# Attention scores by query in four single banks, maxima mostly over 512 columns, and a new order of TensorE's work

## The chip, the cores and the metric

One core of one Trainium2 chip runs the whole program. The metric is the device time of one execution in microseconds (us), the median over runs. The profile is of one execution; its span runs from the first instruction to the last.

## The reference

The reference is a small network over x of 16 x 1024 tokens with 256 features: window attention, a mixture of 16 experts, full attention, and the experts again, each behind a layer norm and with a residual. The change is in the full attention alone, which for 16 sequences of 1024 tokens and 16 heads of 16 features computes

```
scores = einsum('bhqd,bhkd->bhqk', q, k) * d ** (-0.5)
attn = softmax(scores, axis=-1) * (s / sqrt(s - 1))
out = einsum('bhqk,bhkd->bhqd', attn, v) * s ** (-0.5)
y = x + transposed(out) @ w_o.T * hid ** (-0.5)
```

## The kernel before

The stages run one after another: window attention, routing, experts, projection to q, k and v, the full attention (`attention_stage`), routing, experts. The full attention treats two heads of one sequence at a time, a pair `pp`; there are 128 pairs, 8 to a sequence. All engines have their own instruction list, in which the 128 pairs follow each other, and meet by semaphores.

For each pair the scores are computed twice. **Scores by query** (`scores_by_query`, L1893 to L1902) put 128 queries on the partitions and 512 keys on the columns: VectorE only takes each query's maximum from them (`maximum`, L1836 to L1844). There are 16 tiles to a pair: 8 blocks of 128 queries (`qt`), each with two halves of the keys (`h`), and a tile holds both heads (`a`). A tile is two matmuls, one for each head, on rows 0 to 47 and 64 to 111 of the array, so that two of different heads can run beside each other; a tile is then one reduce over 128 x 1024. Two tiles have buffers, `psM[0]` and `psM[1]`, of two banks each. When a pair's 16 tiles are reduced, VectorE joins the two halves into `mx` (L1843), TensorE transposes `mx` (`max_rows`, L1917 to L1919), ScalarE negates it into `nm` (`take_max`, L1792 to L1795), GpSimd splits it into a high and a low part (`split_max`, L1733 to L1743), and SyncE copies these by four DMAs into two more rows of `Q` for each head (`load_max`, L1628 to L1636).

**Scores by key** (`scores_by_key`, L1921 to L1928; `keys` in the order below) put 128 keys on the partitions and 512 queries on the columns, 32 matmuls to a pair (units `u`, with the head alternating), and with the two more rows of `Q` they come with the maximum taken off. The first of a pair waits until the four DMAs have landed:

```python
if u == 0:
    pe.wait_ge(max_loaded[j], (turn + 1) * 64)
```

ScalarE takes the exponential of each (`exps`, L1801) into `P`. The units go through three banks of `psE` in turn, which they share with an output projection (user "out") and the transposed maxima (user "max"): where these stand among the units is set by `OUT_AT` and `MAX_AT`, and ScalarE does `scale_y` (L1812) ahead of unit `OUT_AT`, `take_max` ahead of unit `MAX_AT`, and `take_values` (L1807), which empties the values' bank, ahead of unit `VALUES_AT`. **Values** (`values`, L1930 to L1941) are 16 matmuls for each of 8 blocks of keys; those of a pair from the fourth block on run in the next pair's time (`last_values`). From pair 9 on each pair also has one **output projection** of six matmuls (`output`, L1980), of a token tile of an earlier sequence; ScalarE scales it (`scale_y`), GpSimd adds x to it (`add_x`, L1763 to L1767), SyncE stores it.

TensorE's order within a pair is written out by hand (L1993 to L2001). Scores by query run ahead of scores by key by `LEAD` of the 8 query blocks plus one pair: `ahead` says which pair's tile is due. VectorE does its maxima in the same order, with the reciprocal of the softmax sums (`invert`, L1849) at place `INVERT_AT`. GpSimd's list for a pair is:

```python
if has_out(pp):
    add_x(u, ub, n)          # waits for this pair's scale_y
if there(pp + 1):
    split_max(pp + 1, ...)   # waits for this pair's take_max
if has_turned(pp):
    split_out(...)           # prepares a later output projection
```

SyncE's list for a pair is: loads of q, k and v for three pairs on, the store of the values, `load_max(pp + 1)`, the store of the inverses, and the output's store and loads.

Of the kernel before, what the change touches and what calls it, by code (L numbers as in the profile page):

```python
# [7 lines left out]
AX_X = mybir.AxisListType.X  # L8
# [36 lines left out]
def after(eng, sem, value):  # L45

    if isinstance(value, int) and value <= 0:
        return
    eng.wait_ge(sem, value)
# [1429 lines left out]
def attention_stage(nc, T, stage, x, qk, v, ot, rd, woT, out):  # L1479
# [7 lines left out]
    NP = B * PB  # L1487
    KC = S // 128
    QROW, MROW = 48, 50
# [9 lines left out]
    with ExitStack() as ctx:  # L1499
        sb, ps, sem = tools(nc, ctx, stage)  # L1500
        Q = [sb(f"q{j}", [128, S], F32R) for j in range(4)]
        K = [sb(f"k{j}", [128, S], F32R) for j in range(4)]
        V = [sb(f"v{j}", [128, 2, 2, KC // 2, HD + 1], F32) for j in range(4)]
        P = sb("p", [128, 4 * KC, 512], F32)
        best = [sb(f"best{s}", [128, 2, 2, KC], F32) for s in range(2)]
# [15 lines left out]
        w_raw = sb("w_raw", [128, 2, D], F32)  # L1521
        w_hi = sb("w_hi", [128, 2, D], F32R)
        w_lo = sb("w_lo", [128, 2, D], F32R)
        psM = [ps(f"psM{s}", [128, 2, 512]) for s in range(2)]
        psE = ps("psE", [128, 3, 512])
        psO = ps("psO", [128, 512])

# [8 lines left out]
        m_done, m_taken, mx_ready, mT_done = sem("m_done"), sem("m_taken"), sem("mx_ready"), sem("mT_done")  # L1536
# [12 lines left out]

        LEAD = 5
        OUT_AT, MAX_AT, VALUES_AT, INVERT_AT = 17, 20, 15, 12

        IN_TURN = [user for u in range(NU) for user in (["out"] if u == OUT_AT else ["max"] if u == MAX_AT else []) + [u]]

# [8 lines left out]
        def there(p, end=NP):  # L1565

            return not (isinstance(p, int) and p >= end)

        def first(p):

            return isinstance(p, int) and p <= 0

        def batches(pair):

            for b in range(B):
                for pb in range(PB):
                    pair(b * PB + pb, pb, b)

        def ahead(pp, pb, i):

            return (pp + 1, (pb + 1) % 4, i + LEAD) if i < KC - LEAD else (pp + 2, (pb + 2) % 4, i + LEAD - KC)

        def turn_of(pp, pb, b, n):

            return b * 2 + (pb + n) // 4
# [247 lines left out]

        @block.vector
        def _(dve):
            def maximum(mp, j, qt, h):  # L1836

                dve.wait_ge(m_done, 16 * mp + 2 * qt + h + 1)
                nc.vector.reduce_max(best[j % 2][:, h, :, qt], psM[h][:], AX_X).then_inc(m_taken, 1)  # L1839
                if qt == KC - 1 and h == 1:  # L1840
                    dve.wait_ge(m_taken, 16 * mp + 16)
                    after(dve, mT_done, mp - 1)
                    nc.vector.tensor_tensor(mx[j % 2][:], best[j % 2][:, 0].rearrange("p a q -> p (a q)"),  # L1843
                                            best[j % 2][:, 1].rearrange("p a q -> p (a q)"), ALU.max).then_inc(mx_ready, 1)  # L1844

            def invert(p):

                dve.wait_ge(sums_moved, 16 * (p + 1))
                nc.vector.reciprocal(sums[p % 2][:], sums[p % 2][:]).then_inc(rden_ready, 1)  # L1849

            def divide_end(m):

                span = slice(256 * m, 256 * m + 256)
                dve.wait_ge(end_loaded[m], 32)
                nc.vector.reciprocal(end_den[:, span], end_den[:, span]).then_inc(end_rden_ready, 1)
                dve.wait_ge(end_rden_ready, m + 1)
                nc.vector.tensor_tensor(end_raw[:, span], end_raw[:, span], end_den[:, span], ALU.mult).then_inc(end_oT_ready, 1)

            for j in range(4):
                nc.vector.memset(K[j][32:64, :].bitcast(F32), 1.0).then_inc(ones_ready[0], 1)  # L1860
            nc.vector.memset(psO[:], 0.0).then_inc(values_clear, 1)
            for m in range(2 * (KC + LEAD)):
                maximum(m // 16, m // 16, m % 16 // 2, m % 2)
            dve.wait_ge(w_hi_ready, 1)
            nc.vector.tensor_tensor(w_lo[:], w_raw[:], w_hi[:].bitcast(F32), ALU.subtract).then_inc(w_ready, 1)

            def pair(pp, pb, b):
                for i in range(KC):
                    mp, j, qt = ahead(pp, pb, i)
                    for h in range(2):  # L1870
                        if there(mp):
                            maximum(mp, j, qt, h)
                        if 2 * i + h == INVERT_AT and not first(pp):
                            invert(pp - 1)
            batches(pair)
            divide_end(0)
            for m in range(4):
                if m < 3:
                    divide_end(m + 1)
                span = slice(256 * m, 256 * m + 256)  # L1880
                dve.wait_ge(end_hi_ready, m + 1)
                nc.vector.tensor_tensor(oT_lo[:, 1, span], end_raw[:, span], oT_hi[:, 1, span].bitcast(F32),
                                        ALU.subtract).then_inc(end_lo_ready, 1)
            for n in range(PB):
                dve.wait_ge(wo_done, PB * (B - 1) + n + 1)
                dve.wait_ge(x_loaded[n], 16 * B)
                dve.wait_ge(y_stored[n], 16 * (B - 1))
                nc.vector.scalar_tensor_tensor(out=Y[n][:], in0=psE[:, (n + 1) % 3, 0:256], scalar=OUT_SCALE, in1=X[n][:],
                                               op0=ALU.mult, op1=ALU.add).then_inc(end_y_ready, 1)

        @block.tensor
        def _(pe):
            def scores_by_query(mp, j, turn, qt, h, lead=0):  # L1893

                if qt == 0 and h == 0:
                    pe.wait_ge(qk_loaded[j], (turn + 1) * 192)
                after(pe, m_taken, 16 * mp + 2 * qt + h - 1)
                for a in (lead, 1 - lead):
                    r = slice(64 * a, 64 * a + QROW)
                    last = nc.tensor.matmul(psM[h][:, a, :], Q[j][r, 128 * qt:128 * qt + 128], K[j][r, 512 * h:512 * h + 512],  # L1900
                                            start=True, stop=True)
                last.then_inc(m_done, 1)  # L1902

            def wait_for_bank(pp, user):

# [46 lines left out]
                three_pass(nc, bank[:, 0:256], [(oT_hi[:, k, tok], oT_lo[:, k, tok], w_hi[:, k, :], w_lo[:, k, :])  # L1952
                                                for k in range(2)]).then_inc(wo_done, 1)

            for m in range(2 * (KC + LEAD)):
                scores_by_query(m // 16, m // 16, 0, m % 16 // 2, m % 2)
                if m == 20:
                    max_rows(0, 0, psE[:, 2, :])
            pe.wait_ge(nm_ready, 1)
            pe.wait_ge(values_clear, 1)  # L1960

            def pair(pp, pb, b):
                def query(m, u):

                    mp, mj, qt = ahead(pp, pb, m // 2)
                    if there(mp):
                        scores_by_query(mp, mj, turn_of(pp, pb, b, 1 if m // 2 < KC - LEAD else 2), qt, m % 2,
                                        u % 2)

                def keys(u, end=0):  # L1970

                    for each in range(u, max(u + 1, end)):
                        scores_by_key(pp, pb % 4, turn_of(pp, pb, b, 0), each)

                def last_values(kc, heads=(0, 1)):

                    if not first(pp):
                        values(pp - 1, (pb - 1) % 4, kc, heads)

                def output():  # L1980

                    if has_out(pp):
                        wait_for_bank(pp, "out")
                        u, (ub, n) = out_unit(pp, pb, b)
                        project_out(ub, n, bank(pp, "out"))

                def next_max_rows():

                    if there(pp + 1):
                        wait_for_bank(pp, "max")  # L1990
                        max_rows(pp + 1, (pb + 1) % 4, bank(pp, "max"))

                query(0, 0), keys(0), last_values(3), keys(1), query(1, 2), keys(2, 4), query(2, 4)  # L1993
                last_values(4), keys(4), query(3, 5), keys(5, 7), last_values(5)
                keys(7), query(4, 8), keys(8), query(5, 9), keys(9), last_values(6)
                keys(10), query(6, 11), keys(11, 13), last_values(7, (0,)), keys(13), query(7, 14), keys(14)
                last_values(7, (1,)), query(8, 15), keys(15, 17), output(), query(9, 17), keys(17, 19), query(10, 19)
                keys(19), values(pp, pb % 4, 0, (0,)), next_max_rows(), keys(20), query(11, 21), keys(21, 23), query(12, 23)
                keys(23), values(pp, pb % 4, 0, (1,)), keys(24, 26), query(13, 26), keys(26), values(pp, pb % 4, 1)
                keys(27, 29), query(14, 29), keys(29), query(15, 30), values(pp, pb % 4, 2)  # L2000
                keys(30, 32)  # L2001
            batches(pair)
            for kc in range(3, KC):
                values(NP - 1, (NP - 1) % 4, kc)
            pe.wait_ge(p_ready, NU * NP)
# [52 lines left out]
```

## Time and profile before

| what | us |
|---|---|
| median of 3 runs | 5650.0 |
| lowest and highest of the runs | 5646.15 and 5653.04 |
| span of the profiled execution | 5641.2 |
| the full attention in it, from its first scores by query | 2014 to 4630 |

The profiled execution's own time is not listed beside its span; the median of the runs lies 8.8 us above the span. Of the span, TensorE's matmuls are busy 94%, VectorE 78%, ScalarE 64%, GpSimd 28%. PE is TensorE's matmuls, PEld its weight loads, DVE VectorE, ACT ScalarE, POOL GpSimd, SP SyncE. A matmul's end is modelled, so that its start is what one reads; two that run beside each other on different rows of the array overlap in the rows.

### The profile page before, as it was taken

What the parts mean: (1) busy time and instruction counts of PE and PEld (TensorE: products, weight loads), DVE (VectorE), ACT (ScalarE), POOL (GpSimd) and SP (SyncE); (2) the same over time, 40 slices, a digit from 0 to 9 for tenths busy, and PEclk for the clock granted to TensorE, in tenths of its full rate; (3) what the DMA queues carried; (4) which work ended last, traced back from release to release, by engine and by line L of the source; (5) the groups of instructions that cost most, each with busy time, mean ns of one, the idle gap of its engine ahead of it and who ended that gap; (6) DMA issues with size and microseconds to landing.
All of it is one profiled execution on the core that took longest, in us unless ns stands there. A gap on an engine that the chain in (4) does not pass through costs nothing. (4 is left out here: it accounts for less than half of the span.)

```text
span 5641.2 us, 132881 instructions
## 1 busy us (share of the span) xinstructions
PE 5325.6 (94%) x49324; PEld 3599.8 (64%) x49324; DVE 4401.3 (78%) x7256; ACT 3596.1 (64%) x6690; POOL 1567.1 (28%) x2072
## 2 busy tenths in 40 slices
PE   7999667999989989999999999999999996799999
PEld 6777556999988844444444444444444444699998
DVE  7888686555547779999999999999999977655554
ACT  5777553333325558888888888888888885333332
POOL 4565454333320001111111111111111115433332
PEclk9999879999999979999999999999999998999999
DMA  2222392222218942233333233232333324222221
GB/s 75 78 78 83 118 291 72 90 87 87 88 64 315 332 123 76 82 89 86 87 86 90 85 88 87 87 86 82 90 88 88 86 70 128 81 90 87 88 87 48
DMA packets 460813, 581.96 MB, mean 103 GB/s; under 512 B 89426, under 2 KB 339676, under 8 KB 454248
## 3 DMA queue, kind: packets, MB, share of 16 engines
q1 hardware_dynamic: 434696, 510.71, 29.3%
q0 software_dynamic: 24576, 64.56, 3.5%
q8 instruction: 264, 4.33, 0.3%
q10 hardware_dynamic: 1120, 1.07, 0.1%
q14 instruction: 157, 1.29, 0.1%
HBM read 372.15 MB, written 220.19 MB: 105 GB/s over the span
## 5 line engine op out<-in xcount | busy, mean ns | idle before, releaser
L1839 DVE TENSOR_REDUCE at_best<-at_psM 128x2 f32<-128x1024 f32 x2048 | 2380.5, 1216 | 213.9 <-PE at_psM L1900 213.6
L1801 ACT ACTIVATE at_p<-at_psE 128x512 f32<-128x512 f32 x4096 | 2146.3, 600 | 384.7 <-PE at_psE L1927 382.5
L1927 PE MATMUL at_psE<-at_q,at_k 50*128 50x512 f32 x4096 | 1315.7, 444 | 1.5 <-ACT at_p L1801 0.5
L1900 PE MATMUL at_psM<-at_k,at_q 48*128 48x512 f32 x4096 | 1132.2, 439 | 26.5 <-DMA at_k<-scratch_qk 16.4
L1937 PE MATMUL at_psO<-at_p,at_v 128*17 128x256 f32 x16384 | 1133.6, 383 | 0.0
L1927 PEld LDWEIGHTS at_psE<-at_q,at_k 50*128 50x128 f32 x4096 | 621.5, 185 | 543.3 <-ACT at_p L1801 470.6
L1122 ACT ACTIVATE e_h_hi<-e_psH 128x512 fp32r<-128x512 f32 x512 | 306.4, 598 | 919.4 <-PE e_psH L90 776.9
L1196 DVE SCALAR_TENSOR_TENSOR e_h_lo<-e_psH,e_h_hi 128x512 fp32r<-128x512 f32 x512 | 354.0, 691 | 601.2 <-ACT e_h_hi L1122 536.9
L1937 PEld LDWEIGHTS at_psO<-at_p,at_v 128*17 128x17 f32 x16384 | 351.3, 96 | 589.6 <-issue 235.2
L1900 PEld LDWEIGHTS at_psM<-at_k,at_q 48*128 48x128 f32 x4096 | 520.6, 187 | 157.3 <-DVE at_best L1839 110.7
L90 PE MATMUL e_psE<-e_w_hi,e_h_hi 128*128 128x256 f32 x2048 | 582.4, 284 | 0.0
L90 PE MATMUL e_psE<-e_w_hi,e_h_lo 128*128 128x256 f32 x2048 | 579.6, 283 | 0.0
L90 PE MATMUL e_psE<-e_w_lo,e_h_hi 128*128 128x256 f32 x2048 | 579.2, 283 | 0.0
L1767 POOL TENSOR_TENSOR at_y<-at_y,at_x 128x256 f32<-128x256 f32 x120 | 88.1, 734 | 1347.2 <-ACT at_y L1812 1347.2
L90 PE MATMUL e_psH<-e_xhi,e_w_hi 128*128 128x512 f32 x1024 | 407.0, 397 | 4.7 <-DVE e_xlo L1163 4.7
L90 PE MATMUL e_psH<-e_xlo,e_w_hi 128*128 128x512 f32 x1024 | 406.2, 397 | 0.0
L90 PEld LDWEIGHTS e_psE<-e_w_hi,e_h_hi 128*128 128x128 f32 x2048 | 391.2, 191 | 20.1 <-DVE e_h_lo L1196 0.6
L90 PEld LDWEIGHTS e_psE<-e_w_lo,e_h_hi 128*128 128x128 f32 x2048 | 391.3, 191 | 17.4
L90 PE MATMUL e_psH<-e_xhi,e_w_lo 128*128 128x512 f32 x1024 | 399.8, 390 | 0.0
L90 PEld LDWEIGHTS e_psE<-e_w_hi,e_h_lo 128*128 128x128 f32 x2048 | 391.0, 191 | 0.0
L258 POOL COPY a_pt<-a_pc 32x512 f32<-32x512 f32 x384 | 236.1, 615 | 114.7 <-PE a_psO L541 32.7
L1074 POOL DMA_INDIRECT out_x<-e_y,e_index x124 | 128.2, 1034 | 362.9 <-DVE e_y L1176 333.2
(208 smaller groups left out, 8166.1 us busy)
## 6 DMA issues: line engine op xcount, KB each, us to landing
e_w_raw<-in_w SPq DMA_DIRECT2D x64, 1024.0 KB
at_q<-scratch_qk SPq DMA_DIRECT2D x768, 64.0 KB, 2.3
at_k<-scratch_qk SPq DMA_DIRECT2D x756, 64.0 KB, 2.3
scratch_qk<-cp_qkh SPq DMA_DIRECT2D x64, 512.0 KB
scratch_qk<-cp_qkl SPq DMA_DIRECT2D x64, 512.0 KB
scratch_ot<-at_oT SPq DMA_DIRECT2D x128, 256.0 KB, 2.5
scratch_v<-cp_va SPq DMA_DIRECT2D x32, 544.0 KB
at_v<-scratch_v SPq DMA_DIRECT2D x126, 136.0 KB, 2.6
```

What stands on the lines that cost most here:

```text
L90: last = nc.tensor.matmul(out, a, b, start=start and n == 0, stop=stop and n == len(products) - 1, **kw)
L258: nc.gpsimd.tensor_copy(PT[b][r, :, r], PC[b][r, :, :]).then_inc(pt_ready, 1)
L1074: nc.gpsimd.indirect_dma_start(x, bass.IndirectOffsetOnAxis(ap=index[q][:, t:t + 1], axis=0), Y[s][:, t, :], None, bounds_check=N - 1, oob ...
L1122: nc.scalar.activation(h_hi[f % 2][:], psH[f % 2][:, 0:G], ACT.Relu).then_inc(h_hi_ready, 1)
L1196: nc.vector.scalar_tensor_tensor(out=h_lo[f % 2][:], in0=psH[f % 2][:, 0:G], scalar=0.0, in1=h_hi[f % 2][:].bitcast(F32), op0=ALU.max, op1 ...
L1767: nc.gpsimd.tensor_tensor(Y[n][:], Y[n][:], X[n][:], ALU.add).then_inc(y_ready, 1)
L1801: nc.scalar.activation(P[:, u, :], bank(pp, u), ACT.Exp, scale=HD ** -0.5).then_inc(p_ready, 1)
L1839: nc.vector.reduce_max(best[j % 2][:, h, :, qt], psM[h][:], AX_X).then_inc(m_taken, 1)
L1900: last = nc.tensor.matmul(psM[h][:, a, :], Q[j][r, 128 * qt:128 * qt + 128], K[j][r, 512 * h:512 * h + 512], start=True, stop=True)
L1927: nc.tensor.matmul(bank(pp, u), K[j][r, 128 * kc:128 * kc + 128], Q[j][r, 512 * half:512 * half + 512], start=True, stop=True).then_inc(e_ ...
L1937: last = nc.tensor.matmul(psO[32 * q:32 * q + HD + 1, 256 * a:256 * a + 256], V[j][:, kc // 4, a, kc % 4, :], P[:, 4 * kc + 2 * (q // 2) + ...
```

## The change

`psM` becomes one tile of four banks, each written and given back by itself. A tile's two heads are issued one at a time (`k`), which of them first is said by `FIRST_HEAD`; tiles alternate between banks 0, 1 and 2, 3. In 13 of the 16 tiles of a pair VectorE reduces each head's 512 columns by itself and frees that bank; in the three of `WHOLE` it reduces both heads at once, as before. `LEAD` is now 8 of 16 tiles (four query blocks; it was five). TensorE's order is new: single heads of scores by query stand between scores by key, and values are split by head at other places. `OUT_AT` moves from 17 to 24, `MAX_AT` from 20 to 19, `VALUES_AT` from 15 to 16, `INVERT_AT` from 12 to 10. The lists of GpSimd and SyncE are as they were.

```diff
@@ -1521,7 +1521,7 @@
         w_raw = sb("w_raw", [128, 2, D], F32)
         w_hi = sb("w_hi", [128, 2, D], F32R)
         w_lo = sb("w_lo", [128, 2, D], F32R)
-        psM = [ps(f"psM{s}", [128, 2, 512]) for s in range(2)]
+        psM = ps("psM", [128, 4, 512])
         psE = ps("psE", [128, 3, 512])
         psO = ps("psO", [128, 512])
@@ -1549,8 +1549,22 @@
-        LEAD = 5
-        OUT_AT, MAX_AT, VALUES_AT, INVERT_AT = 17, 20, 15, 12
+        NT = 2 * KC
+        LEAD = 8
+        OUT_AT, MAX_AT, VALUES_AT, INVERT_AT = 24, 19, 16, 10
+        FIRST_HEAD = (1, 1, 1, 1, 1, 1, 1, 1, 1, 1, 1, 1, 1, 1, 1, 0)
+        WHOLE = (8, 11, 13)
+        def maxima_by(tile, k):
+            return sum(1 if t in WHOLE else 2 for t in range(tile)) + (1 if tile in WHOLE else k + 1)
+        MAXIMA = maxima_by(NT - 1, 1)
+        def head_and_bank(tile, k):
+            head = FIRST_HEAD[tile] ^ k
+            return head, 2 * (tile % 2) + (head if tile in WHOLE else k)
         IN_TURN = [user for u in range(NU) for user in (["out"] if u == OUT_AT else ["max"] if u == MAX_AT else []) + [u]]
@@ -1576,9 +1590,9 @@
                 for pb in range(PB):
                     pair(b * PB + pb, pb, b)
-        def ahead(pp, pb, i):
-
-            return (pp + 1, (pb + 1) % 4, i + LEAD) if i < KC - LEAD else (pp + 2, (pb + 2) % 4, i + LEAD - KC)
+        def ahead(pp, pb, t):
+            return (pp + 1, (pb + 1) % 4, t + LEAD) if t < NT - LEAD else (pp + 2, (pb + 2) % 4, t + LEAD - NT)
         def turn_of(pp, pb, b, n):
@@ -1833,12 +1847,19 @@
         @block.vector
         def _(dve):
-            def maximum(mp, j, qt, h):
-
-                dve.wait_ge(m_done, 16 * mp + 2 * qt + h + 1)
-                nc.vector.reduce_max(best[j % 2][:, h, :, qt], psM[h][:], AX_X).then_inc(m_taken, 1)
-                if qt == KC - 1 and h == 1:
-                    dve.wait_ge(m_taken, 16 * mp + 16)
+            def maximum(mp, j, tile):
+                qt, h = tile // 2, tile % 2
+                if tile in WHOLE:
+                    dve.wait_ge(m_done, 2 * NT * mp + 2 * tile + 2)
+                    nc.vector.reduce_max(best[j % 2][:, h, :, qt], psM[:, 2 * h:2 * h + 2, :], AX_X).then_inc(m_taken, 1)
+                else:
+                    for k in range(2):
+                        a, bank = head_and_bank(tile, k)
+                        dve.wait_ge(m_done, 2 * NT * mp + 2 * tile + k + 1)
+                        nc.vector.reduce_max(best[j % 2][:, h, a:a + 1, qt], psM[:, bank:bank + 1, :], AX_X).then_inc(m_taken, 1)
+                if tile == NT - 1:
+                    dve.wait_ge(m_taken, MAXIMA * (mp + 1))
                     after(dve, mT_done, mp - 1)
                     nc.vector.tensor_tensor(mx[j % 2][:], best[j % 2][:, 0].rearrange("p a q -> p (a q)"),
                                             best[j % 2][:, 1].rearrange("p a q -> p (a q)"), ALU.max).then_inc(mx_ready, 1)
@@ -1859,19 +1880,18 @@
             for j in range(4):
                 nc.vector.memset(K[j][32:64, :].bitcast(F32), 1.0).then_inc(ones_ready[0], 1)
             nc.vector.memset(psO[:], 0.0).then_inc(values_clear, 1)
-            for m in range(2 * (KC + LEAD)):
-                maximum(m // 16, m // 16, m % 16 // 2, m % 2)
+            for m in range(NT + LEAD):
+                maximum(m // NT, m // NT, m % NT)
             dve.wait_ge(w_hi_ready, 1)
             nc.vector.tensor_tensor(w_lo[:], w_raw[:], w_hi[:].bitcast(F32), ALU.subtract).then_inc(w_ready, 1)
             def pair(pp, pb, b):
-                for i in range(KC):
-                    mp, j, qt = ahead(pp, pb, i)
-                    for h in range(2):
-                        if there(mp):
-                            maximum(mp, j, qt, h)
-                        if 2 * i + h == INVERT_AT and not first(pp):
-                            invert(pp - 1)
+                for t in range(NT):
+                    mp, j, tile = ahead(pp, pb, t)
+                    if there(mp):
+                        maximum(mp, j, tile)
+                    if t == INVERT_AT and not first(pp):
+                        invert(pp - 1)
             batches(pair)
             divide_end(0)
             for m in range(4):
@@ -1890,16 +1910,17 @@
         @block.tensor
         def _(pe):
-            def scores_by_query(mp, j, turn, qt, h, lead=0):
-
-                if qt == 0 and h == 0:
+            def scores_by_query(mp, j, turn, tile, k):
+                qt, h = tile // 2, tile % 2
+                a, bank = head_and_bank(tile, k)
+                if tile == 0 and k == 0:
                     pe.wait_ge(qk_loaded[j], (turn + 1) * 192)
-                after(pe, m_taken, 16 * mp + 2 * qt + h - 1)
-                for a in (lead, 1 - lead):
-                    r = slice(64 * a, 64 * a + QROW)
-                    last = nc.tensor.matmul(psM[h][:, a, :], Q[j][r, 128 * qt:128 * qt + 128], K[j][r, 512 * h:512 * h + 512],
-                                            start=True, stop=True)
-                last.then_inc(m_done, 1)
+                before = (tile - 2) % NT
+                after(pe, m_taken, MAXIMA * (mp - (tile < 2)) + maxima_by(before, bank - 2 * h))
+                r = slice(64 * a, 64 * a + QROW)
+                nc.tensor.matmul(psM[:, bank, :], Q[j][r, 128 * qt:128 * qt + 128], K[j][r, 512 * h:512 * h + 512],
+                                 start=True, stop=True).then_inc(m_done, 1)
             def wait_for_bank(pp, user):
@@ -1952,20 +1973,21 @@
                 three_pass(nc, bank[:, 0:256], [(oT_hi[:, k, tok], oT_lo[:, k, tok], w_hi[:, k, :], w_lo[:, k, :])
                                                 for k in range(2)]).then_inc(wo_done, 1)
-            for m in range(2 * (KC + LEAD)):
-                scores_by_query(m // 16, m // 16, 0, m % 16 // 2, m % 2)
+            for m in range(NT + LEAD):
+                for k in range(2):
+                    scores_by_query(m // NT, m // NT, 0, m % NT, k)
                 if m == 20:
                     max_rows(0, 0, psE[:, 2, :])
             pe.wait_ge(nm_ready, 1)
             pe.wait_ge(values_clear, 1)
             def pair(pp, pb, b):
-                def query(m, u):
-
-                    mp, mj, qt = ahead(pp, pb, m // 2)
+                def query(t, halves=(0, 1)):
+                    mp, mj, tile = ahead(pp, pb, t)
                     if there(mp):
-                        scores_by_query(mp, mj, turn_of(pp, pb, b, 1 if m // 2 < KC - LEAD else 2), qt, m % 2,
-                                        u % 2)
+                        for k in halves:
+                            scores_by_query(mp, mj, turn_of(pp, pb, b, 1 if t < NT - LEAD else 2), tile, k)
                 def keys(u, end=0):
@@ -1990,16 +2012,19 @@
                         wait_for_bank(pp, "max")
                         max_rows(pp + 1, (pb + 1) % 4, bank(pp, "max"))
-                query(0, 0), keys(0), last_values(3), keys(1), query(1, 2), keys(2, 4), query(2, 4)
-                last_values(4), keys(4), query(3, 5), keys(5, 7), last_values(5)
-                keys(7), query(4, 8), keys(8), query(5, 9), keys(9), last_values(6)
-                keys(10), query(6, 11), keys(11, 13), last_values(7, (0,)), keys(13), query(7, 14), keys(14)
-                last_values(7, (1,)), query(8, 15), keys(15, 17), output(), query(9, 17), keys(17, 19), query(10, 19)
-                keys(19), values(pp, pb % 4, 0, (0,)), next_max_rows(), keys(20), query(11, 21), keys(21, 23), query(12, 23)
-                keys(23), values(pp, pb % 4, 0, (1,)), keys(24, 26), query(13, 26), keys(26), values(pp, pb % 4, 1)
-                keys(27, 29), query(14, 29), keys(29), query(15, 30), values(pp, pb % 4, 2)
-                keys(30, 32)
+                last_values(2, (1,)), last_values(3, (0,)), keys(0), query(0, (0,)), keys(1), query(0, (1,))
+                query(1, (0,)), keys(2), last_values(3, (1,)), last_values(4, (0,)), query(1, (1,)), keys(3, 5)
+                query(2, (0,)), keys(5), query(2, (1,)), last_values(4, (1,)), last_values(5, (0,)), query(3), keys(6)
+                query(4, (0,)), keys(7, 9), last_values(5, (1,)), last_values(6, (0,)), keys(9), query(4, (1,))
+                keys(10), query(5), keys(11), last_values(6, (1,)), keys(12), query(6), keys(13), last_values(7, (0,))
+                keys(14, 16), query(7), last_values(7, (1,)), keys(16), query(8), keys(17, 19), query(9, (0,))
+                values(pp, pb % 4, 0), next_max_rows(), keys(19), query(9, (1,)), keys(20), query(10, (0,)), keys(21)
+                query(10, (1,)), values(pp, pb % 4, 1, (0,)), keys(22), query(11, (0,)), keys(23), query(11, (1,))
+                output(), query(12, (0,)), keys(24, 26), query(12, (1,)), keys(26), query(13, (0,))
+                values(pp, pb % 4, 1, (1,)), query(13, (1,)), keys(27, 29), query(14, (0,))
+                values(pp, pb % 4, 2, (0,)), query(14, (1,)), keys(29, 31), query(15), keys(31)
             batches(pair)
+            values(NP - 1, (NP - 1) % 4, 2, (1,))
             for kc in range(3, KC):
                 values(NP - 1, (NP - 1) % 4, kc)
             pe.wait_ge(p_ready, NU * NP)
```

## Rows read from the trace of the kernel before

**Rows 1.** The page: the span.
```profile
span 5641.2 us, 132881 instructions
```

**Rows 2.** Windows of the attention: us, busy us of each engine, TensorE's granted clock.
```profile
2060.00:4600.00 2540.00, 2538.06 (x24665) 1232.66 (x24664) 2330.38 (x2236) 2170.77 (x4339) 395.41 (x724) 1.00 0.30 86
```

**Rows 3.** TensorE's timeline of one pair: start, length, instructions (merged where alike).
```profile
2999.55 0.63 PE L1937 MATMUL at_psO<-at_p,at_v 128*17 128x256 f32 x8
3000.11 0.28 PE L1919 MATMUL at_psE<-ident,at_mx 128*16 128x128 f32 x1
3000.33 0.50 PE L1927 MATMUL at_psE<-at_q,at_k 50*128 50x512 f32 x1
...
3002.05 0.63 PE L1937 MATMUL at_psO<-at_p,at_v 128*17 128x256 f32 x8
...
3006.61 0.50 PE L1927 MATMUL at_psE<-at_q,at_k 50*128 50x512 f32 x2
...
3007.51 1.06 PE L1937 MATMUL at_psO<-at_p,at_v 128*17 128x256 f32 x16
3008.50 0.50 PE L1927 MATMUL at_psE<-at_q,at_k 50*128 50x512 f32 x1
...
3009.64 1.06 PE L1937 MATMUL at_psO<-at_p,at_v 128*17 128x256 f32 x16
```

**Rows 4.** VectorE's timeline of the same pair, from its start to the next's.
```profile
2998.97 4.62 DVE L1839 TENSOR_REDUCE at_best<-at_psM 128x2 f32<-128x1024 f32 x4 [0.16 <-PE at_psM L1900]
3003.51 0.24 DVE L1849 RECIPROCAL at_sums<-at_sums 128x16 f32<-128x16 f32 x1
...
3019.41 4.62 DVE L1839 TENSOR_REDUCE at_best<-at_psM 128x2 f32<-128x1024 f32 x4 [0.16 <-PE at_psM L1900]
```

**Rows 5.** VectorE by line and form, whole program: count, busy us, mean ns, idle before.
```profile
L440 DVE TENSOR_REDUCE a_mx<-a_psS 128x16 f32<-128x512 f32 x128 | 83.3, 651 | 7.3 <-PE a_psS L528 7.3
...
L1843 DVE TENSOR_TENSOR at_mx<-at_best 128x16 f32<-128x16 f32 x128 | 22.5, 176 | 4.4
```

**Rows 6.** ScalarE's timeline in the same pair.
```profile
3015.17 2.56 ACT L1801 ACTIVATE at_p<-at_psE 128x512 f32<-128x512 f32 x5 [0.54 <-PE at_psE L1927]
3017.58 0.63 ACT L1807 ACTIVATE at_oT<-at_psO 128x512 f32<-128x512 f32 x1
```

**Rows 7.** All engines from one output projection to the next scores by key.
```profile
3017.97 0.39 PE L90 MATMUL at_psE<-at_w_hi,at_oT_hi 128*128 128x256 f32 x1
...
3018.87 0.50 PE L1900 MATMUL at_psM<-at_k,at_q 48*128 48x512 f32 x2
...
3019.04 0.43 ACT L1812 ACTIVATE at_y<-at_psE 128x256 f32<-128x256 f32 x1
...
3019.65 0.74 POOL L1767 TENSOR_TENSOR at_y<-at_y,at_x 128x256 f32<-128x256 f32 x1 [15.48 <-ACT at_y L1812]
...
3021.53 0.28 POOL L1741 CAST at_nm_hi<-at_nm 16x128 fp32r<-16x128 f32 x1 [1.14 <-ACT at_nm L1795]
...
3024.46 0.63 SPq L1636 DMA_DIRECT2D at_q<-at_nm_lo  x1
...
3027.62 0.40 PE L1927 MATMUL at_psE<-at_q,at_k 50*128 50x512 f32 x1
```

**Rows 8.** SyncE's timeline: a small DMA, then one whose issue waits for it.
```profile
3046.02 0.57 SPq L1665 DMA_DIRECT2D scratch_rd<-at_sums  x1
3048.13 0.62 SPq L1676 DMA_DIRECT2D at_raw<-scratch_ot  x1
```

**Rows 9.** Waits in 2100 to 4600: who for whom, us, times, longest.
```profile
POOL at_y L1767 <- ACT at_y L1812: 1311.8, 102, 16.0
...
POOL at_oT_hi L1757 <- PE at_psE L90: 231.3, 14, 16.5
DVE at_best L1839 <- PE at_psM L1900: 200.6, 483, 1.0
...
PEld at_psE L1927 <- DMA at_q<-at_nm_lo: 0.7, 1, 0.7
```

## The prediction

> **What bounds the kernel now.** I read the windows first, for the stage; then TensorE's timeline of one pair, since TensorE takes everything in order; then VectorE's and ScalarE's; then the way from an output projection to the next pair's first scores by key, across five engines; last the waits. The change touches the full attention alone, in which 2540 us of the span of 5641.2 us are one steady pattern at full clock [rows 1, 2]. A pair takes 3019.41 - 2998.97 = 20.44 us [rows 4]. TensorE has hardly a gap in it [rows 2], but as its ends are modelled I read it by starts.
>
> TensorE's time splits into blocks of values and stretches of 512-column matmuls between them. From the starts: a block of 16 values takes 3008.50 - 3007.51 = 0.99, a block of 8 0.56, the transpose 0.22, the output projection 0.90 [rows 3, 7]. A stretch goes in rounds of two matmuls on different heads, an odd one filling a round alone: 5 matmuls, three rounds, take 0.90, and 7, four rounds, 1.14 [rows 3], so a round is 0.24 and two rounds 0.66. One stretch does not fit: the eight matmuls from 3000.33 to 3002.05 take 1.72 [rows 3] where four rounds ask 1.14; there TensorE waits some 0.6 for ScalarE and VectorE. By the written order a pair has six blocks of 16 (5.94), four of 8 (2.24), five stretches of four rounds, four of three and two of two (5.70 + 3.60 + 1.32), the transpose and the output (1.12): 19.9 of TensorE's own work, and with the stall of 0.6 it is 20.5, the measured pair but for 0.06.
>
> VectorE spaces four queued reduces over 1024 columns 3003.51 - 2998.97 = 4.54 apart, 1.135 each [rows 4]: 16 of them, the reciprocal's 0.24 [rows 4] and the joining's 0.18 [rows 5] are 18.6, which leaves 1.8 of a pair; most of it is its wait for TensorE (200.6 us over some 122 pairs, 1.6 each, [rows 9]). ScalarE spaces exponentials (3017.58 - 3015.17) / 5 = 0.48 [rows 6]; 32 with its three other operations are about 16.8. TensorE bounds, VectorE is second.
>
> **The change part by part.** *TensorE's order.* The new one has eleven blocks of values, five of 16 (4.95) and six of 8 (3.36). Its stretches are of 3, 3, 3, 3, 2, 2, 3, 3, 2, then the output, 3, 2, and 4 rounds (tile 15 starts on the head that the unit before it has): seven of 0.90, four of 0.66, one of 1.14, so 10.08. With transpose and output: 19.5. That is 0.4 less work, and the 0.6 of stall may go.
>
> *Maxima over 512 columns.* Instead of 16 reduces there are 26 of 512 columns and three of 1024. The trace has no queued reduce of 512. From below it is half of 1.135, 0.57, with no fixed cost at all; from above the 0.651 that a reduce of 512 lasts when each stands alone [rows 5]. A reduce of this kind over 1024 is spaced closer than it lasts, so I take 0.60, between. Then VectorE needs 26 x 0.60 + 3 x 1.135 + 0.42 = 19.4 (18.6 to 20.8) a pair: more than before by 0.8, and level with TensorE. The ring gives a bank back after 0.6 instead of 1.135, so the wait of VectorE for TensorE should shrink.
>
> *Lead of 8 tiles.* Two tiles fewer are reduced ahead of the first pair: about -2.3 us once, +1 for the halved reduces there.
>
> *ScalarE's places.* `take_values` at 16 leaves values' first block 0.9 of TensorE's time after the last block of the pair before; I put up to 0.1 there, and cover for the rest, as ScalarE has 16.8 of work.
>
> *The output at 24 behind the maxima at 19.* This decides. GpSimd's list is unchanged: `add_x` first, which waits for this pair's `scale_y`, and `split_max` behind it. Before, the output stands at 17 and the maxima at 20; `add_x` is done at 3020.39 and `split_max` starts at 3021.53 because it waits for ScalarE's `take_max` [rows 7]. After, `take_max` comes first and is no help: GpSimd sits in `add_x` (its largest wait now, 1311.8 us, [rows 9], which was harmless) until ScalarE has reached unit 24. Queued behind it are the split, SyncE's four DMAs, and the first scores by key of the next pair, behind which all of TensorE waits.
>
> Its price, from the output's first matmul (3017.97, [rows 7]): `scale_y` starts 1.07 later, `add_x` at 1.68, and ends at 2.42; the split starts there, within 0.1; from the split's start to the issue of the last of the four DMAs 3024.46 - 3021.53 = 2.93; so 5.38. To this comes the landing, which no row of these DMAs shows, as TensorE does not wait for them now. From below I take 1.8 for it, under the 3048.13 - 3046.02 = 2.11 that a small DMA takes from issue to the next issue that waits for it [rows 8]; from above 3.16, the time from the last issue to the first scores by key [rows 7], which sufficed in all but one pair of that window [rows 9]. It is most like the DMA of [rows 8], so 2.1: the first scores by key may start 7.5 after the output does.
>
> TensorE's own work over the same way is: output 0.90, three rounds 0.90, 8 values 0.56, two rounds 0.66, 8 values 0.56, four rounds 1.14, 16 values 0.99, so 5.7. It stalls 1.8 a pair. The rest of the pair, from the first scores by key to the output, is 19.5 - 5.7 = 13.8. In that loop no engine can catch up, since each pair's output waits for its own first scores by key: a pair takes 13.8 + 7.5 = 21.3 us (21.0 to 22.3). VectorE's 19.4 and ScalarE's 16.8 lie inside it; their stalls in the way of 5.7 are covered too, and cost only as far as they fall in the 13.8. What is late next is SyncE's list behind the four DMAs, the inverses, the output's store and the loads: it moves back by about 3 us against the pair and feeds later pairs only, so I cost it at nothing; were a load late all the same, its wait would add to the 21.3. While TensorE stalls, VectorE empties its four banks (2.4 us of work) and then idles, as does ScalarE. Once in a sequence GpSimd also waits for an output in `split_out` (14 times in the window, [rows 9]) and does two more operations, which I put at 0.7 an eighth of the time: 21.4.
>
> **Sum.** 118 of the 128 pairs have an output ahead of another pair: 118 x (21.4 - 20.44) = +113. The first nine have none and go by TensorE with small stalls, 19.8: 9 x -0.64 = -6. Start: -1. The span becomes 5641 + 106 = 5747, and with the 8.8 by which the median of the runs lies above the span, 5756 us.
>
> **Rivals.** *The chain is covered* (faster). If the DMAs landed within 0.3 of their issue, or the split did not queue behind `add_x`, the pair would go at the pace of TensorE and VectorE, 19.5 and 19.4, with 0.3 for their meeting: 19.8, 127 x -0.64 = -81, 5569 us. It turns from loss to gain where the first scores by key can start 20.44 - 13.8 = 6.6 after the output, a landing of 1.25; the 2.11 of [rows 8] speaks against it, and the unchanged list of GpSimd.
>
> *VectorE becomes the bound* (slower). At 0.651 a reduce, the upper row, a pair needs 26 x 0.651 + 3.4 + 0.42 = 20.8 of VectorE, still under 21.3, and it then adds perhaps 0.5 to the 13.8, where TensorE would wait for banks: 21.9, 5756 + 59 = 5815. It decides from about 0.67 a reduce, where VectorE's sum reaches 21.3: that takes a fixed part of 0.2 in the 1.135 of 1024 columns, (1.135 + 0.2) / 2 = 0.67, and my 0.60 supposes one of 0.065. The Trainium skill, VectorE: DVE Perf Modes, Side-by-side, gives about 150 cycles of start for an instruction beside one cycle an element at 0.96 GHz: an estimate of 0.70 for 512 and so some 22 us a pair, about 5870 us. By that rule, 1024 would take 1.23, and the trace has 1.135 between queued ones, so it does not agree here.
>
> *No difference.* Gain and chain cancel only if the landing is near 1.25.
>
> **How the numbers follow.** The chain as forecast has 0.80; the covered chain 0.08; VectorE as the bound 0.09; a cancelling of both 0.03. Within the first, the landing from 1.8 to 3.16 gives pairs of 21.1 to 22.4 and 5720 to 5875 us. Predicted is 5756; the range for 8 in 10 is 5695 to 5860. A change of 0.2%, 11 us, is about what a measurement of this kernel can tell: faster 0.08, same 0.03, slower 0.89.
>
> **What the profile would show.** Right: a wait of TensorE at the first scores by key for the DMAs `at_q<-at_nm_lo`, some 1.5 to 2 us in nearly every pair from the tenth on and none before; `split_max` straight behind `add_x`; a pair of 21.3; VectorE's reduces of 512 near 0.6 apart and its idle time about 2 a pair; ScalarE idle around the first scores by key. Wrong: pairs of 20 us or less with `split_max` ahead of the output, or TensorE waiting for VectorE's banks instead.

## The result and the profile after

The changed kernel takes 5756.6 us (median of 4 runs, 5746.13 to 5764.53), the kernel before 5649.3 (4 runs): a ratio of 1.0192, interval 1.0178 to 1.0205. It is slower, by the way that was forecast, and the forecast time of 5756 is met; but two of the terms in its sum missed and cancelled, as told below.

In the profiled execution (span 5757.4) the full attention, from its first scores by query to its last by key, takes 2747.6 us, against 2646.5 before. It also starts 14.5 us later, behind stages that were not changed; over all the traces here it starts between 2011 and 2029 us, so these 14.5 us are no effect of the change. The windows of the changed kernel, the answer to [rows 2] (TensorE, its loads, VectorE, ScalarE, GpSimd, granted clock):

```profile
2060.00:4600.00 2540.00, 2371.96 (x23696) 1106.42 (x23694) 2326.66 (x3708) 2113.70 (x4180) 372.00 (x693) 0.99 0.30 83
```

TensorE now has gaps. The waits of the changed kernel between 2100 and 4600, beside [rows 9]:

```profile
POOL at_y L1781 <- ACT at_y L1826: 1445.7, 97, 21.4
...
PEld at_psE L1948 <- DMA at_q<-at_nm_lo: 216.1, 110, 3.5
DVE at_best L1855 <- PE at_psM L1922: 176.5, 115, 3.6
...
POOL at_nm_hi L1755 <- ACT at_nm L1809: 111.7, 7, 18.6
```

The wait for the four DMAs stood once in [rows 9]; here it stands 110 times, 2.0 us each, counted at the weight load; TensorE's matmuls are idle 1.38 for it in the usual pair, as in the second row of the timeline below. `split_max` waited for ScalarE's `take_max` 123 times in the same window of the kernel before; now 7 times. The timeline of the changed kernel shows the whole loop, from the end of one chain to the end of the next, the answer to [rows 7]:

```profile
3003.04 0.64 SPq L1650 DMA_DIRECT2D at_q<-at_nm_lo  x1
...
3004.85 0.49 PE L1948 MATMUL at_psE<-at_q,at_k 50*128 50x512 f32 x1 [1.38 <-DMA at_q<-at_nm_lo]
...
3018.82 0.39 PE L90 MATMUL at_psE<-at_w_hi,at_oT_hi 128*128 128x256 f32 x1
...
3019.84 0.39 ACT L1826 ACTIVATE at_y<-at_psE 128x256 f32<-128x256 f32 x1
...
3020.40 0.73 POOL L1781 TENSOR_TENSOR at_y<-at_y,at_x 128x256 f32<-128x256 f32 x1 [7.73 <-ACT at_y L1826]
...
3021.07 0.28 POOL L1755 CAST at_nm_hi<-at_nm 16x128 fp32r<-16x128 f32 x1
...
3024.02 0.63 SPq L1650 DMA_DIRECT2D at_q<-at_nm_lo  x1
...
3025.82 0.49 PE L1948 MATMUL at_psE<-at_q,at_k 50*128 50x512 f32 x1 [0.74 <-DMA at_q<-at_nm_lo]
```

The split (3021.07) stands straight behind `add_x`, with no idle time. From the first scores by key to the output are 13.97 us, from the output to the next first scores by key 7.00, of which the last DMA's landing takes 1.80: a pair of 20.97. In the chain of the last row TensorE waits less for the DMAs, 0.74, since on the way its weight loads had waited 0.42 and 0.41 for VectorE and 0.24 for ScalarE; the pair is no longer for that. VectorE's reduces of 512 columns, eight in a row:

```profile
2999.36 4.87 DVE L1860 TENSOR_REDUCE at_best<-at_psM 128x1 f32<-128x512 f32 x8
```

Read from `split_max` to `split_max`, the first nine pairs, which have no output, take 19.40 each; of the 118 behind them the median is 20.96, but the mean 21.38, as some are near 22.5 or more. One of those, in windows of the changed kernel ahead of, in and behind the stretch that follows the stall, and two of its rows:

```profile
2401.00:2404.20 3.20, 1.08 (x18) 0.37 (x16) 1.82 (x4) 1.25 (x3) 0.00 (x0) 1.00 0.02 5
2404.30:2407.60 3.30, 3.30 (x22) 1.31 (x22) 1.82 (x2) 1.57 (x3) 0.00 (x0) 0.50 0.12 27
2407.70:2411.00 3.30, 3.30 (x44) 1.65 (x44) 2.73 (x4) 2.20 (x5) 1.14 (x3) 1.00 0.63 201
```
```profile
2404.28 0.79 PE L1948 MATMUL at_psE<-at_q,at_k 50*128 50x512 f32 x1 [2.21 <-DMA at_q<-at_nm_lo]
...
2405.86 1.91 PE L1958 MATMUL at_psO<-at_p,at_v 128*17 128x256 f32 x16
```

After an idle time of 2.21 us TensorE ran 3.3 us at a granted clock of 0.50, 1.2 GHz: 16 values took 1.91 instead of 1.06. The clock falls to 0.50 behind the stall in 17 of the 118 pairs, and all 17 are lengthened: from the first scores by key to the output most of them take 15.5 instead of 13.95.

### The profile page after: what moved, and what is told of

Same layout as the page of the kernel before. It is cut to its first block and busy times, and to the rows that moved or that the text cites. A ratio compares the mean times of both kernels' runs of the same rounds, so it can differ in the third digit from the quotient of the medians.

```text
span 5757.4 us, 134545 instructions
## 1 busy us (share of the span) xinstructions
PE 5259.2 (91%) x49324; PEld 3523.1 (61%) x49324; DVE 4489.9 (78%) x8920; ACT 3623.3 (63%) x6690; POOL 1560.4 (27%) x2072
## 5 line engine op out<-in xcount | busy, mean ns | idle before, releaser
L1860 DVE TENSOR_REDUCE at_best<-at_psM 128x1 f32<-128x512 f32 x3328 | 2049.4, 679 | 28.5 <-PE at_psM L1922 19.9
L1948 PE MATMUL at_psE<-at_q,at_k 50*128 50x512 f32 x4096 | 1331.3, 443 | 177.9 <-DMA at_q<-at_nm_lo 175.7
L1922 PE MATMUL at_psM<-at_k,at_q 48*128 48x512 f32 x4096 | 1333.6, 444 | 21.5 <-DMA at_k<-scratch_qk 16.9
L1958 PE MATMUL at_psO<-at_p,at_v 128*17 128x256 f32 x16384 | 1174.3, 388 | 1.8
L1948 PEld LDWEIGHTS at_psE<-at_q,at_k 50*128 50x128 f32 x4096 | 655.9, 187 | 608.0 <-ACT at_p L1815 291.4
L1922 PEld LDWEIGHTS at_psM<-at_k,at_q 48*128 48x128 f32 x4096 | 646.1, 188 | 300.1 <-DVE at_best L1860 149.5
L1855 DVE TENSOR_REDUCE at_best<-at_psM 128x2 f32<-128x1024 f32 x384 | 469.4, 1223 | 189.7 <-PE at_psM L1922 189.4
```

The costliest lines, as they stand in the source:

```text
L1855: nc.vector.reduce_max(best[j % 2][:, h, :, qt], psM[:, 2 * h:2 * h + 2, :], AX_X).then_inc(m_taken, 1)
L1860: nc.vector.reduce_max(best[j % 2][:, h, a:a + 1, qt], psM[:, bank:bank + 1, :], AX_X).then_inc(m_taken, 1)
L1922: nc.tensor.matmul(psM[:, bank, :], Q[j][r, 128 * qt:128 * qt + 128], K[j][r, 512 * h:512 * h + 512], start=True, stop=True).then_inc(m_do ...
L1948: nc.tensor.matmul(bank(pp, u), K[j][r, 128 * kc:128 * kc + 128], Q[j][r, 512 * half:512 * half + 512], start=True, stop=True).then_inc(e_ ...
L1958: last = nc.tensor.matmul(psO[32 * q:32 * q + HD + 1, 256 * a:256 * a + 256], V[j][:, kc // 4, a, kc % 4, :], P[:, 4 * kc + 2 * (q // 2) + ...
```

## The experiments

Theory: the output behind the maxima puts `split_max` into GpSimd's queue behind `add_x`, and the loop of 13.9 + 7.0 us is the pair. First rival: reduces of 512 columns, or TensorE's new order, cost the time.

**e1, the list turned.**

```diff
+                if there(pp + 1):
+                    split_max(pp + 1, ...)
                 if has_out(pp):
                     ...
                     add_x(u, ub, n)
-                if there(pp + 1):
-                    split_max(pp + 1, ...)
```

> The changed kernel with GpSimd's list for a pair turned: split_max ahead of add_x. Theory (the maxima queue behind add_x, which waits for the output at unit 24): TensorE's wait for the DMAs at the first scores by key goes in seven pairs of eight, a pair takes 19.5 to 19.9 us, and one pair in eight still waits, because split_out holds GpSimd until the output there; with that about 20.0 on average, 5757 - 118 x 1.36 = about 5597 us. Rival (the reduces over 512 columns or TensorE's new order make it slower): the wait goes but turns into waits for VectorE or ScalarE, and the time stays within 20 us of 5757.

Measured: 5559.2 us, ratio to the kernel before 0.9836 (0.982 to 0.9853). Two statements of one engine's list, exchanged, give 197 us. The time is 38 us under the theory's estimate. The median pair is 19.52; 14 pairs still wait for the DMAs, and with them the mean is 19.77. The waits of e1 in 2300 to 4500:

```profile
POOL at_nm_hi L1755 <- ACT at_nm L1809: 1094.5, 97, 14.7
...
PEld at_psE L1948 <- DMA at_q<-at_nm_lo: 29.0, 14, 2.4
```

The theory stands, the rival falls: the rest of the change is worth a gain.

**e5, the last wait too.**

```diff
+                if pb == 0 and has_turned(pp - 1):
+                    u, k, m = turned_unit(pp - 1, 7)
+                    split_out(u, 1, k, m, b - 1)      # behind split_max, ahead of add_x
-                if has_turned(pp):
+                if has_turned(pp) and pb < 7:
                     ...
```

> As e1, and the eighth split_out of a sequence, which waits for the next pair's output, is put into that pair, behind its split_max. Theory: the last wait for the DMAs goes too (in e1 14 pairs stalled 2.1 us each, 1.55 of it lost), every pair takes 19.52, and the time is 5559 - 14 x 1.55 = about 5537 us. Rival (those pairs are long for another reason, as the loads): 5559 within 6 us.

Measured: 5525.5 us, 0.9793 (0.9775 to 0.981), the fastest: 2.1% under the kernel before, 4.0% under the changed one. The pairs with an output take 19.51, and the wait for the DMAs stands once, with 0.4 us. Its windows:

```profile
2300.00:4500.00 2200.00, 2198.32 (x22435) 1039.39 (x22435) 2187.89 (x3497) 1993.22 (x3949) 372.53 (x679) 1.00 0.33 91
```

**e7, all maxima by halves**, in e5.

```diff
-        WHOLE = (8, 11, 13)
+        WHOLE = ()
```

> As e5 with the maxima of all 16 tiles over 512 columns. Theory (VectorE bounds): three reduces of 1024 columns at 1.135 become six at 0.60, 0.2 more of VectorE a pair, 127 x 0.2 = +25: about 5562 us. Rival (TensorE bounds): 5537 within 6 us, or less, since banks come back sooner.

Measured: 5532.8 us, 0.9795 (0.9782 to 0.9809), the pair 19.51 as in e5. The theory of this run missed: what VectorE needs more is not paid. Its windows, and 17 reduces in a row:

```profile
2300.00:4500.00 2200.00, 2198.33 (x22441) 1030.79 (x22441) 2196.03 (x3836) 1994.17 (x3949) 372.92 (x680) 1.00 0.33 91
```
```profile
2999.79 10.29 DVE L1865 TENSOR_REDUCE at_best<-at_psM 128x1 f32<-128x512 f32 x17
```

With 0.68 for the last, the reduces are 0.60 apart. So VectorE needs 26 x 0.60 + 3 x 1.135 + 0.42 = 19.4 a pair in e5 and 32 x 0.60 + 0.42 = 19.6 in e7, the whole of a pair: in e7 it is busy 2196 of 2200 us. TensorE's own 19.5 is level with both. That the pair of e7 is no longer than that of e5 says that VectorE did not bound e5; which of the two bounds e7, no run separates.

**e6, all maxima whole**, in e5.

```diff
-        WHOLE = (8, 11, 13)
+        WHOLE = tuple(range(16))
```

> As e5 with the maxima of all 16 tiles over 1024 columns, in the same four banks and the same order of TensorE. Theory (with GpSimd's list mended VectorE bounds at 19.4 a pair, and its time is 29 reduces): VectorE then needs only 18.6, but a bank comes back only after 1.135 and only once both heads are there, so TensorE and VectorE wait for each other as in the kernel before: 20.0 to 20.5 a pair, 5600 to 5660 us. Rival (finer reduces are worth nothing, their 13 fixed costs are a loss): the pair goes down to TensorE's 19.5 or under, 5500 to 5537 us.

Measured: 5893.4 us, 1.0428 (1.0412 to 1.0444), a pair of 22.30, worse than both expectations. TensorE and VectorE wait for each other:

```profile
PEld at_psM L1927 <- DVE at_best L1860: 300.8, 790, 0.8
DVE at_best L1860 <- PE at_psM L1927: 296.2, 395, 1.2
```

In this order of TensorE, heads of one tile stand far apart, and by these waits a bank that comes back late holds up what follows; no run varies the distance alone. With this order the small reduces are worth 2.8 us a pair, for 0.8 more of VectorE.

**e2, the later output alone, in the kernel before.**

```diff
-        OUT_AT, MAX_AT, VALUES_AT, INVERT_AT = 17, 20, 15, 12
+        OUT_AT, MAX_AT, VALUES_AT, INVERT_AT = 24, 20, 15, 12
-    last_values(7, (1,)), query(8, 15), keys(15, 17), output(), query(9, 17), ...
+    last_values(7, (1,)), query(8, 15), keys(15, 17), query(9, 17), ...
-    keys(23), values(pp, pb % 4, 0, (1,)), keys(24, 26), ...
+    keys(23), values(pp, pb % 4, 0, (1,)), output(), keys(24, 26), ...
```

> The kernel before with one thing of the change: the output projection stands at unit 24 instead of 17, behind the maxima at 20; reduces, banks, order and lead as before. Theory: TensorE's own work from the output to the next first scores by key is 0.90 + 0.90 + 0.99 + 1.14 + 0.99 + 0.57 = 5.5 us, the chain from the output to the DMAs' landing 7.0, so it stalls 1.5 in nearly every pair, of which the 0.6 of the earlier stall may be given back: 21.0 to 21.9 a pair, 5650 + 118 x (0.6 to 1.5) = 5720 to 5825 us. Rival (512-column reduces or the new order cost the time): 5650 within 15 us.

Measured: 6026.5 us, 1.0651 (1.0633 to 1.0669): the sign is the theory's, the size 2 to 5 times over it. The timeline of e2:

```profile
2294.20 0.19 PEld L1900 LDWEIGHTS at_psM<-at_k,at_q 48*128 48x128 f32 x2 [0.55 <-DVE at_best L1839]
...
2298.94 0.38 PE L90 MATMUL at_psE<-at_w_hi,at_oT_hi 128*128 128x256 f32 x1
...
2305.93 0.49 PE L1927 MATMUL at_psE<-at_q,at_k 50*128 50x512 f32 x1 [1.26 <-DMA at_q<-at_nm_lo]
...
2308.11 3.49 DVE L1839 TENSOR_REDUCE at_best<-at_psM 128x2 f32<-128x1024 f32 x3 [2.04 <-PE at_psM L1900]
```

The chain is 6.99, as in the changed kernel, but the rest of the pair is 15.8: VectorE, for which two tiles at most stand ready, idles 2.04 across the stall, and later TensorE waits for it (the first row, of the pair before). The median pair is 22.81, the mean 23.67.

**e9, e2 with GpSimd's list of e5.**

```diff
+                if there(pp + 1):
+                    split_max(pp + 1, ...)
+                if pb == 0 and has_turned(pp - 1):
+                    ...                               # the eighth split_out, as in e5
                 if has_out(pp):
                     ...
                     add_x(u, ub, n)
-                if there(pp + 1):
-                    split_max(pp + 1, ...)
                 ...
```

> The kernel of e2 (the kernel before with the output at unit 24) with GpSimd's list as in e5: split_max first, and the eighth split_out of a sequence behind the next split_max. Theory (what e2 lost, it lost by the queue behind add_x): the wait for the DMAs goes, and the pair is again what TensorE and VectorE make it, 20.3 to 20.8, about 5630 to 5700 us. Rival (the later output itself cost e2 its 373 us, by VectorE's starving or the banks): it stays over 5900 us.

Measured: 5755.2 us, 1.0181 (1.0165 to 1.0196), a pair of 21.26. So of e2's 373 us some 271 come from the queue, and the other 102 from the later place itself, which neither expectation had: in the old order TensorE waits more for VectorE's banks, 162.7 us in 2300 to 4500 against 72.6 in the kernel before, and about as long for ScalarE. The row of e9:

```profile
PEld at_psM L1905 <- DVE at_best L1844: 162.7, 412, 0.6
```

**e3, the output back at 17 in the changed kernel**, GpSimd's list as it was.

```diff
-        OUT_AT, MAX_AT, VALUES_AT, INVERT_AT = 24, 19, 16, 10
+        OUT_AT, MAX_AT, VALUES_AT, INVERT_AT = 17, 19, 16, 10
-                ... keys(16), query(8), keys(17, 19), query(9, (0,))
+                ... keys(16), query(8), output(), keys(17, 19), query(9, (0,))
-                output(), query(12, (0,)), keys(24, 26), ...
+                query(12, (0,)), keys(24, 26), ...
```

> The changed kernel with only the output back at unit 17, between two query tiles, and GpSimd's list as it was. Theory: split_max again waits for ScalarE and not for add_x, no wait for the DMAs at the first scores by key, a pair at 19.5 to 20.1 us (the output now parts TensorE's tiles at a place that was not made for it): 5540 to 5610 us. Rival: no gain, 5757 within 20 us.

Measured: 5668.4 us, 1.0029 (1.0017 to 1.0042), over the theory's range and under the rival's; all pairs are near 20.65. The wait for the DMAs goes, as the theory says, but 1.1 of the 1.9 us is lost again. Behind the output's place VectorE runs out of tiles (first row), and TensorE waits for ScalarE (second row; VectorE's and TensorE's timelines of e3):

```profile
3004.93 1.89 DVE L1860 TENSOR_REDUCE at_best<-at_psM 128x1 f32<-128x512 f32 x3 [0.97 <-PE at_psM L1922]
```
```profile
3007.01 0.18 PEld L1948 LDWEIGHTS at_psE<-at_q,at_k 50*128 50x128 f32 x1 [0.31 <-ACT at_p L1815]
```

Most of this is not the output's own work: the first nine pairs, which have no output, take 20.20 in e3 and 19.40 in the changed kernel, and in them only the place differs that `OUT_AT` keeps for the output in the turn of the three banks of `psE`. So the output at 24 suits the new order, and GpSimd's list was the place to mend.

**e8, a shorter chain.**

```diff
-                sp.wait_ge(nm_lo_ready, pp + 1)
-                for a in range(2):
-                    # high part, low part
+                for part, (ready, nm_part) in enumerate(((nm_hi_ready, nm_hi), (nm_lo_ready, nm_lo))):
+                    sp.wait_ge(ready, pp + 1)
+                    for a in range(2):
+                        # this part
```

> The changed kernel, GpSimd's list as it is, with SyncE's four DMAs of a pair in another order: the two of the high part wait only for the high part, the two of the low part follow. Theory (each pair is the loop of 13.9 us from the first scores by key to the output and the 7.0 back): the first DMA goes 0.4 to 0.5 us earlier and with it the last, the pair shortens by the same: 20.5, 5757 - 118 x 0.45 = about 5704 us, less still if fewer pairs lose clock. Rival (something else bounds the pair): 5757 within 12 us.

Measured: 5677.2 us, 1.0053 (1.0037 to 1.0068). The median pair is 20.44, 0.52 less, as the loop asks, and the time is 27 us under the theory's: from the output to the next first scores by key are 6.47 instead of 7.01, and the other way stays 13.96. Of the gain, 0.52 x 118 is 61 of 79 us, and pairs that lost clock are 11 instead of 17.

**e4 and e10, the stall filled.** Ahead of the first scores by key, four matmuls of one head (e4) or twelve on both heads in turn (e10) into banks that the next tile overwrites. In e10:

```diff
+                def busy():
+                    ...
+                        for n in range(12):
+                            a, bank = head_and_bank(tile, n % 2)
+                            r = slice(64 * a, 64 * a + QROW)
+                            nc.tensor.matmul(psM[:, bank, :], Q[mj][r, ...], K[mj][r, ...], start=True, stop=True)
-                last_values(2, (1,)), last_values(3, (0,)), keys(0), query(0, (0,)), ...
+                last_values(2, (1,)), last_values(3, (0,)), busy(), keys(0), query(0, (0,)), ...
```

> The changed kernel with four more matmuls ahead of the first scores by key of each pair with an output: the first scores by query, written four times more into the bank that they are then written to (work without use). Theory of the long pairs (in one pair of eight or so the stall is long, TensorE's granted clock falls to 0.5 for 3.3 us after it, 1.5 us lost): the clock stays at 1.00, some 18 pairs lose 1.5 us less, about 5730 us. Rival (those pairs are long because the DMAs land late, and the clock costs nothing): 5757 within 10 us, or more if the four matmuls overrun the stall.

> As e4 with twelve matmuls in the stall, in turn on the two heads (six rounds, some 1.4 us in place of the 1.4 to 1.9 of idle time), into the two banks of the tile that is due next. Theory (the granted clock falls after the longest stalls and costs 1.5 us each time): it stays at 1.00 in all pairs and some 16 pairs get 1.5 us shorter, about 5733 us. Rival (the clock is set by something else, or the long pairs are due to late DMAs): it falls in as many pairs as before, 5757 within 12 us.

Measured: e4 5767.1 us, 1.0206 (1.0189 to 1.0223), no gain; the clock still falls in 14 pairs of 118, so it decides nothing. e10 5742.5 us, 1.0165 (1.0151 to 1.0179): the clock falls in one pair of 118, and the pairs that were 22.5 are 20.95. That is the theory, pair by pair. The whole gains only 14 us, with intervals that just touch, as other pairs in e10 are 21.6 to 22.3; in some of these the filling runs right up to first scores by key that start late, so that it may hold them up itself. How much the clock costs in all is left open.

## Why the prediction was right, and where it was not

- *TensorE's own work, 19.5 a pair.* Right: 19.51 in e5, where the wait for the DMAs is gone.
- *Reduces of 512 columns at 0.60.* Right: eight of them take 4.87 in the changed kernel, with 0.68 for the last 0.60 apart, as in e7. So VectorE did not become the bound of the changed kernel. The estimate of 0.70 that was worked out from the Trainium skill, VectorE: DVE Perf Modes, Side-by-side, is near the 0.68 that one reduce lasts, but queued reduces come 0.60 apart, and the measurement decides.
- *The queue behind `add_x`.* Right, in place and kind: e1 takes it away with 197 us, e8 shortens it and the pair by the same 0.5, e9 does the same to e2.
- *The size of the chain, 7.5.* Mis-sized: 7.0. The landing was taken as 2.1 from [rows 8] and measured 1.8; `scale_y`, `add_x` and the split came 0.05, 0.05 and 0.07 sooner. The way from first scores by key to output was 13.97 for 13.8. The usual pair is 20.96, not 21.3, and TensorE's stall in it 1.38, not 1.8.
- *Once in a sequence, 0.1 a pair.* Too small: the mean is 0.42 over the median. The eighth `split_out` accounts for 0.83 of one pair in eight, the 0.1 that was forecast. The clock that falls after stalls, 1.5 us in most of 17 pairs, 0.2 a pair, was not forecast at all. The rest are pairs whose DMAs come late: their last issue up to 0.6 later than usual, or the first scores by key up to 3.4 behind it instead of 1.8.
- *First nine pairs at 19.8.* They took 19.40, and 20.58 before: -11 us instead of -6.
- *The sum.* Pair 21.38 against the forecast 21.4, so the time is met. The mechanism is right, but that the time fits to 1 us is luck: the chain was taken 0.35 a pair too long and the unevenness 0.3 too small, and the two cancel.
- *The covered chain as the faster rival, 5569 us.* Its price is borne out by e1, which is that kernel but for 14 pairs, with 5559, and by e5 with 5525.5; the 0.3 a pair put there for the meeting of TensorE and VectorE was not needed.

## What to carry to other kernels

When a step moves, read the lists of the engines that were not edited: a wait in one of them may now come ahead of what the next stage needs, and everything behind it in that list is late. Such a wait is seen in the profile before as a large harmless idle time (1311.8 us of `add_x`, [rows 9]); ask of each what stands behind it, and at what place of the pair it would hurt. Where two statements of a list have no order between them, put the one first whose consumer is nearest.

## What the runs showed of the hardware

In an otherwise dense stream TensorE's granted clock fell to 0.50, 1.2 GHz, for 3.3 us or longer behind single stalls: in 17 of 118 pairs of the changed kernel and in 29 of e2. In the changed kernel most falls cost 1.5 us, behind stalls of 2.2 in place of the usual 1.4.

The length of the stall alone does not decide. In the changed kernel the clock fell behind 13 of 17 idle times of 2.2 us or more, behind 4 of 6 between 1.7 and 2.1, and in these pairs behind none that was shorter, among them the usual 1.4. In e8 it fell behind 7 of 12 idle times of 1.7, in e2 behind 9 of 89 near 1.3, and in e1 behind none of 12 of 1.5 and two of 1.9. What else decides is open.

With the stall filled by twelve matmuls on both heads the clock held in 117 of 118 pairs. With four on one head, which left some 0.2 us of idle time in the usual pair and 1.1 in those that were longest, it held in 104. The two fillings differ in length and in heads, so which of these made the difference is not shown.
